# Eight expert tiles of the first five token tiles run while the last two token tiles are routed

### Which function is being tuned?

```python
x = x + xattn(layernorm(x), ctx_512, ...)          # 16 heads, 64 keys
h = layernorm(x)
logits = einsum('bsh,eh->bse', h, router_w) + expert_bias
scores = softmax(logits)
top_w, top_idx = top_k(scores, 4)
top_w = top_w / sum(top_w)
act = silu(h @ gate_proj[e]) * (h @ up_proj[e])    # 256 -> 224
x = x + sum over the 4 experts of top_w * (act @ down_proj[e])
```

### Which lines change?

With five token tiles scattered, the count of each of the first eight experts is raised to at least 128, and the first 128 rows of each of these experts become one of eight fixed expert tiles. These eight are put by hand between the attention of the last token tile, the routing of the last two, and the tables. The tables now describe the tiles from the ninth on. The exponent of the router's weights is taken as e to the power x on GpSimd instead of on ScalarE, and VectorE sums it. The expert phase uses PSUM banks 0 to 5, where transposes have one bank each instead of two; banks 6 and 7 stay with the routing. Five matmuls on zeros ahead of the expert phase are gone.

```diff
+PH = 8
+SEEN = 5
+NT = (B * S * TOPK + PH * P - E) // P + E
...
+            def scattered(n):
+
+                for k in range(XB):
+                    sp.wait_ge(sent[k], 16 * TOPK * len(range(k, n, XB)))
...
+            for t in range(T - 1):
+                store(t)
+            scattered(SEEN)
+            for j in range(UN):
+                load(0, j, j * CAP)
+            store(T - 1)
+            for j in range(UN, PH):
+                load(0, j, j * CAP)
+
+            scattered(T)
+            sp.wait_ge(tab_ready, 4)
+            used = tiles_used(mybir.EngineType.SP)
+            load(PH // UN, 0, first_rows(mybir.EngineType.SP, PH, 1)[0])
+            with sp.Fori(PH // UN, SURE) as q:
...
+            def top(t):
+                if no_tile(t):
+                    return
+                gp.wait_ge(setup, 5)
+                gp.wait_ge(rt, 6 * t + 2)
+                if positive(t):
+                    gp.wait_ge(xtra, 4 * t)
+                gp.tensor_tensor(X4[:, :], NAT[:, :], D4[:, :], ALU.pow).then_inc(top_exp, 1)
+
+            def place(t, ks=range(TOPK)):
...
-            for t in range(T + 1):
-                rstd2(t)
-                place(t - 1)
+            for i in range(1, T):
+                top(i - 2)
+                rstd2(i - 1)
+                place(i - 2)
+            top(T - 2)
+            rstd2(T - 1)
+            place(T - 2, range(0, TOPK // 2))
+            top(T - 1)
+            place(T - 2, range(TOPK // 2, TOPK))
+            place(T - 1)
 
             gp.wait_ge(x1_stored, 16 * T)
             gp.wait_ge(zeroed, 16)
-
-            gp.wait_ge(tab_ready, 3)
-            used = tiles_used(mybir.EngineType.Pool)
...
+            for k in range(PH):
+                steps(0, (k,))
+            gp.wait_ge(tab_ready, 4)
+            used = tiles_used(mybir.EngineType.Pool)
+            with gp.Fori(PH // UN, SURE) as q:
...
-                act.activation(D4[:, :], D4[:, :], ACT.Exp, accum_out=S4[:, :]).then_inc(top_exp, 1)
...
+                if isinstance(g, int) and g < PH:
+                    act.activation(IDX[:, j % UN:j % UN + 1], XG[:, j % UN, D + E:XR], ACT.Copy).then_inc(idx_ready, 1)
+                    return
...
+            rows_t(0, 0)
+            latent(T - 1, 0)
+            latent(T - 1, 1)
+            xt2(T - 2)
+            for k in range(PH):
+                steps(0, (k,))
+                if k == 1:
+                    xt2(T - 1)
+            act.wait_ge(tab_ready, 4)
+            act.wait_ge(mask_ready, 1)
+            used = tiles_used(mybir.EngineType.Activation)
+            with act.Fori(PH // UN, SURE) as q:
...
+                dve.tensor_reduce(S4[:, :], X4[:, :], AX.X, ALU.add).then_inc(xtra, 1)
...
+                if t == SEEN - 1:
+                    dve.wait_ge(rk_read, t + 1)
+                    dve.tensor_tensor(RUN[:, :], RUN[:, :], FLOOR, ALU.max).then_inc(floored, 1)
...
+            weight(0, 0, 0)
+            weight(0, 1, 1)
+            router(T - 2)
+            product(0, 0)
+            residual(T - 1)
+            weights(T - 2)
+            norm2(T - 1)
+            tally(T - 2)
+            weight(0, 2, 2)
+            product(0, 1)
+            weight(0, 3, 3)
+            router(T - 1)
+            product(0, 2)
+            weigh(0, 0)
+            weights(T - 1)
+            tally(T - 1)
+            weight(0, 4, 4)
+            product(0, 3)
+            weigh(0, 1)
+            tiles_of_experts()
+            weight(0, 5, 5)
+            product(0, 4)
+            weigh(0, 2)
+            first_rows_of_tiles()
+            weight(0, 6, 6)
+            product(0, 5)
+            weigh(0, 3)
+            tables()
+            weight(0, 7, 7)
+            product(0, 6)
+            weigh(0, 4)
+            dve.wait_ge(tab_ready, 4)
+            used = tiles_used(mybir.EngineType.DVE)
+            weight(0, 8, experts(mybir.EngineType.DVE, PH, 1)[0])
+            product(0, 7)
+            weigh(0, 5)
+            with dve.Fori(PH // UN, SURE) as q:
...
-            for _ in range(5):
-                pe.matmul(bank[7][:, 0:D], ZERO[:, 0:P], ZERO[:, :], start=True, stop=True)
-            pe.wait_ge(tab_ready, 3)
...
-                    last = pe.transpose(bank[j % 2][:, c * P:(c + 1) * P], XG[:, j % UN, c * P:(c + 1) * P], IDN)
+                    last = pe.transpose(bank[0][:, c * P:(c + 1) * P], XG[:, j % UN, c * P:(c + 1) * P], IDN)
...
-                    last = pe.transpose(bank[4 + j % 2][0:FH, c * P:(c + 1) * P], AC[:, j % 2, c * FH:(c + 1) * FH], IDN)
+                    last = pe.transpose(bank[1][0:FH, c * P:(c + 1) * P], AC[:, j % 2, c * FH:(c + 1) * FH], IDN)
...
-                    last = pe.matmul(bank[6 + j % 2][:, 0:D], ACT_T[:, j % 2, c, :],
+                    last = pe.matmul(bank[4 + j % 2][:, 0:D], ACT_T[:, j % 2, c, :],
...
+            def fore(k):
+                turn(0, k + 1)
+                gate_up(0, k, k)
+
+            def aft(k):
+                turn_act(0, k - 1)
+                down(0, k - BEHIND, k - BEHIND)
+
+            turn(0, 0)
+            route(T - 2)
+            fore(0)
+            logits(T - 2)
+            for q in range(NP):
+                project(T - 1, q)
+            fore(1)
+            aft(1)
+            pe.wait_ge(x1_done, T)
+            ranks(T - 2)
+            route(T - 1)
+            fore(2)
+            logits(T - 1)
+            aft(2)
+            fore(3)
+            ranks(T - 1)
+            aft(3)
+            fore(4)
+            aft(4)
+            fore(5)
+            aft(5)
+            tables()
+            fore(6)
+            aft(6)
+            fore(7)
+            aft(7)
+            pe.wait_ge(tab_ready, 4)
+            used = tiles_used(mybir.EngineType.PE)
+            with pe.Fori(PH // UN, SURE) as q:
```

More of the change, by code:

```diff
@@ L2 @@
+import math
 from contextlib import ExitStack
@@ L38 @@
 NOWHERE = 8192
-C_IDN, C_ROPE_C, C_ROPE_S, C_HALF, C_IOTA, C_STEP, C_UPTO, C_G, C_GP, C_TRI, C_END = (
-    int(v) for v in np.cumsum([0, P, DC, DC, 2, E, E * T, E * E, 1, 1, P]))
+C_IDN, C_ROPE_C, C_ROPE_S, C_HALF, C_IOTA, C_STEP, C_UPTO, C_G, C_GP, C_FLOOR, C_BASE, C_TRC, C_TRI, C_END = (
+    int(v) for v in np.cumsum([0, P, DC, DC, 2, E, E * T, E * E, 1, 1, E, E, E, P]))
 def build(nc, x, ctxd, const, wqrp, wkrb, kcqT_a, kcqp_b, wq, kckv, woT, rwT, bias, wgu, wd, out):
@@ L67, in build @@
         GROW = CN[:, C_GP:C_GP + 1]
+        FLOOR = CN[:, C_FLOOR:C_FLOOR + E]
+        BASE = CN[:, C_BASE:C_BASE + E]
+        TRC = CN[:, C_TRC:C_TRC + E]
         KR = sb("KR", [P, B, DC])
@@ L113, in build @@
         W4 = sb("W4", [P, TOPK])
+        X4 = sb("X4", [P, TOPK])
+        NAT = sb("NAT", [P, TOPK])
         S4 = sb("S4", [P, 1])
@@ L128, in build @@
         CUM = sb("CUM", [P, E, E])
+        CS = sb("CS", [P, E])
         CI = sb("CI", [P, E])
@@ L178, in build @@
         sent = [sem(f"sent{k}") for k in range(XB)]
-        padded, mask_ready = sem("padded"), sem("mask_ready")
+        padded, mask_ready, floored = sem("padded"), sem("mask_ready"), sem("floored")
         acc_done, part_in = [sem("even_done"), sem("odd_done")], [[sem(f"part{a}{c}") for c in range(CH)] for a in range(2)]
@@ L255, in _ @@
             sp.dma_start(BI[:, :], bias).then_inc(ld["router"], 16)
-            sp.wait_ge(setup, 4)
+            sp.wait_ge(setup, 5)
             sp.dma_start(rows[0:ROWS, :].rearrange("(e c) i -> c e i", c=CAP)[0:P, :, :],
@@ L266, in _, with store @@
             sp.dma_start(odd.rearrange("(t p) i -> p t i", p=P), ZERO[:, :].unsqueeze(1).to_broadcast([P, T, D])).then_inc(zeroed, 16)
-            for t in range(T):
+            def store(t):
                 sp.wait_ge(x1_done, t + 1)
                 sp.dma_start(out[t * P:(t + 1) * P, :], X[:, t, :]).then_inc(x1_stored, 16)
[L272 to L275, removed]
+            def scattered(n):
+                for k in range(XB):
+                    sp.wait_ge(sent[k], 16 * TOPK * len(range(k, n, XB)))
             def load(q, j, row):
@@ L289, in steps @@
                     load(q, k + 1, row)
-            load(0, 0, first_rows(mybir.EngineType.SP, 0, 1)[0])
-            steps(0, range(UN))
-            with sp.Fori(1, SURE) as q:
+            for t in range(T - 1):
[11 more added lines that the diff above has]
+            with sp.Fori(PH // UN, SURE) as q:
                 steps(q, range(UN))
@@ L312, in _ @@
             gp.memset(CB[:, :, :, :], 0.0).then_inc(cb_zero, 1)
+            gp.memset(NAT[:, :], math.e).then_inc(setup, 1)
             gp.memset(PADR[:, 0:D + E], 0.0).then_inc(setup, 1)
@@ L345, in place @@
                 gp.wait_ge(place_done, t + 1)
-                for k in range(TOPK):
+                for k in ks:
                     gp.indirect_dma_start(out=rows, out_offset=bass.IndirectOffsetOnAxis(ap=PLACE[:, t % XB, k:k + 1], axis=0),
                                           in_=XE[:, t % XB, :], in_offset=None).then_inc(sent[t % XB], 16)
```

(130 more changed lines are left out.)

13 lines of the change are left out of this document (2 added, 11 removed).

### What does the profiler show before the change?

The page is one execution under the profiler, slowest core; times in us unless marked ns, Lnnn a source line. Parts: engine busy times, 40 slices in busy tenths (PEclk is TensorE's granted clock), DMA queues, the critical chain, the costliest instruction groups (busy, mean ns, idle before and its releaser), DMA issues.

```text
span 286.1 us, 6919 instructions
## 1 busy us (share of the span) xinstructions
PE 241.0 (84%) x2020; PEld 173.7 (61%) x2021; DVE 118.8 (42%) x404; ACT 129.8 (45%) x512; POOL 104.6 (37%) x92
## 2 busy tenths in 40 slices
PE   8688989999999999561779899999999999999200
PEld 6678677888887888241535565666565665656100
DVE  0635525376576585666212243342332333423203
ACT  2443658778688686603023343443433433434000
POOL 2250000006345154357301544644545545546500
PEclk9899999999999999996669999999999999999955
DMA  7999999999221121122221435555444445364476
GB/s 252 401 415 388 295 366 427 323 266 303 95 83 59 42 99 40 59 97 80 83 74 40 78 63 89 83 76 98 79 66 88 72 78 95 63 99 70 49 208 247
DMA packets 22361, 42.83 MB, mean 150 GB/s; under 512 B 3664, under 2 KB 17104, under 8 KB 21840
## 3 DMA queue, kind: packets, MB, share of 16 engines
q1 hardware_dynamic: 13456, 29.75, 31.7%
q0 software_dynamic: 7152, 8.68, 18.3%
q10 hardware_dynamic: 1728, 4.07, 3.9%
HBM read 28.30 MB, written 15.11 MB: 152 GB/s over the span
## 4 chain that ended last, share of the span: by engine, by line
PE 58%; DMA 20%; DVE 7%; ACT 6%; issue 3%; ACTq 2%; POOL 1%; SPq 1%; POOLq 0%; DVEq 0%
PE bank L1126 18%; PE bank L967 9%; DMA XN<-rows 8%; PE bank L1150 7%; PE bank L1022 5%; DMA KVD<-ctxd 5%; ACT WORK L467 4%; PE bank L1115 4%; PE bank L985 3%; PE bank L995 3%; PE bank L1008 3%; DMA odd<-WORK,IDX 2%; DMA out<-WORK,IDX 2%; PE bank L1139 2%; DVE WORK L651 1%
## 5 line engine op out<-in xcount | busy, mean ns | idle before, releaser
L1126 PE MATMUL bank<-WGU,XN 128*128 x156 | 69.8, 571 | 0.0
L373 POOL DMA_INDIRECT out<-WORK,IDX x20 | 31.2, 1558 | 47.0 <-DVE WORK L842 42.9
L347 POOL DMA_INDIRECT rows<-XE,PLACE x32 | 31.8, 994 | 34.3 <-DVE PLACE L747 25.7
L1150 PE MATMUL bank<-STAGE,CA 112*128 x156 | 40.0, 379 | 0.0
L467 ACT ACTIVATE WORK<-bank,NM 128x64 f32<-128x64 f32 x128 | 38.1, 352 | 3.3 <-DVE NM L641 3.2
L373 POOL DMA_INDIRECT odd<-WORK,IDX x19 | 29.5, 1553 | 25.6 <-DVE WORK L842 21.2
L1126 PEld LDWEIGHTS bank<-WGU,XN 128*128 128x128 f32 x156 | 27.5, 197 | 17.6 <-issue 15.4
L556 ACT ACTIVATE WORK<-bank 128x224 f32<-128x224 f32 x39 | 13.9, 358 | 49.3 <-PE bank L1126 49.3
L832 DVE TENSOR_TENSOR WORK<-WORK,bank 128x224 f32<-128x224 f32 x39 | 15.1, 387 | 47.9 <-ACT WORK L556 47.9
L403 ACT ACTIVATE XN<-bank 128x256 f32<-128x256 f32 x40 | 15.4, 384 | 35.5 <-PE bank L1115 35.5
L1022 PE MATMUL bank<-N,WORK 128*128 128x256 f32 x128 | 31.2, 389 | 0.3 <-ACT WORK L403 0.3
(11 more groups left out here) (126 smaller groups left out, 301.3 us busy)
## 6 DMA issues: line engine op xcount, KB each, us to landing
WGU<-wgu SPq DMA_DIRECT2D x1, 7168.0 KB, 28.4
XN<-rows SPq DMA_DIRECT2D x40, 136.5 KB, 2.5
STAGE<-wd SPq DMA_DIRECT2D x1, 3584.0 KB, 33.6
rows<-PADR SPq DMA_DIRECT2D x1, 2184.0 KB, 24.8
STAGE<-wq SPq DMA_DIRECT2D x4, 512.0 KB, 14.8
STAGE<-woT SPq DMA_DIRECT2D x2, 1024.0 KB, 19.8
WORK<-kcqT_a SPq DMA_DIRECT2D x2, 512.0 KB, 9.2
X<-x ACTq DMA_DIRECT2D x2, 512.0 KB, 8.8
```

The costliest lines, as they stand in the source:

```text
L347: gp.indirect_dma_start(out=rows, out_offset=bass.IndirectOffsetOnAxis(ap=PLACE[:, t % XB, k:k + 1], axis=0), in_=XE[:, t % XB, :], in_off ...
L373: gp.indirect_dma_start(out=out if j % 2 == 0 else odd, out_offset=bass.IndirectOffsetOnAxis(ap=IDX[:, j % UN:j % UN + 1], axis=0), in_=YW ...
L1126: last = pe.matmul(bank[2 + j % 2][:, 0:2 * F], XGT[:, j % 2, c, :], WGU[:, bass.ds(e, 1), c, :].rearrange("p a f -> p (a f)"), start=(c = ...
L1150: last = pe.matmul(bank[6 + j % 2][:, 0:D], ACT_T[:, j % 2, c, :], WD[:, bass.ds(e, 1), c, :].rearrange("p a f -> p (a f)"), start=(c == 0 ...
```

### How long did it take before?

| what | before |
|---|---|
| median of 3 runs | 290.02 us |
| the profiled execution, its own time | 288.26 us |
| its span | 286.1 us |
| mean granted TensorE clock | 0.938 |
| TensorE busy | 241.0 us (84%) |
| VectorE busy | 118.8 us (42%) |
| ScalarE busy | 129.8 us (45%) |
| GpSimd busy | 104.6 us (37%) |
| expert tiles (matmuls of line 1126, 4 each) | 39 |

### Did it help?

Change in run time: -4.4%.

The changed kernel took 277.32 us in the median of 4 runs (275.80 to 280.49), against 290.27 us before (4 runs). The ratio is 0.956, with a 95% interval of 0.947 to 0.965: 13 us faster. 39 expert tiles run, as before: the matmuls of gate and up, 4 for a tile, are 156 in both profiles.

The account below looks back on a forecast made before the run. TensorE was taken to bound the expert phase and to starve before it. From 290 us, 17 us (18 gained less 1 for late adds) came off and 2 for padding went on: 275 us, range 268 to 283.

Parts of the forecast that it names:

- The gain at the ninth gate: Eight tiles, 24 us of TensorE, fill its wait before the ninth tile: 153.2 at best against 171.2, 18 us gained.
- late adds: GpSimd's adds follow the last scatter; with four buffers the fifth to eighth tiles wait for them, 1 us lost.
- The last scatter: In the router chain, expert work on VectorE delays GpSimd's last scatter from 138.28 to about 142.
- Padding: Early experts under 128 rows after five token tiles are padded, adding half a tile to one, 2 us.
- The power on GpSimd: Router's exponent moved to GpSimd: costs little, since attention is bound by TensorE; no size given.

### Why was the prediction right, and which of its steps missed?

**The main cause.** The kernel is 13 us faster because TensorE works on eight expert tiles where it had waited for the last routing. In 126:142 it was busy 7.0 of 16 us before, at a granted clock of 0.81 and then 0.55, and 14.9 us after, at 1.00. The turn ahead of the ninth tile's gate moved from 171.17 to 155.28. With four such tiles instead of eight the kernel took 285.67 us. With none of them, but with the power on GpSimd, fewer PSUM banks and no matmuls on zeros, it took 294.25 us where before gave 291.17. So the gain is that of the early tiles, and eight bring more than four. More than eight were not run.

**The gain at the ninth gate** was forecast as 18 us less 1 us for late adds. In the profiles it is 15.9 us, so the mechanism and nearly its size were right.

**The last scatter** of rows was put at about 142, where it had started at 138.28 before. It started at 142.79.

**What holds up the ninth tile.** The prediction had the fifth to eighth tiles wait for GpSimd's adds, which stand behind the scatters, because four buffers are in use, and took 1 us for it. The reason was right; the tile and the size were not. The early tiles did not wait, as TensorE was busy 14.9 of 16 us. The ninth tile's load did: the last scatter had landed at 145.27, the first add landed at 147.90, and only then could the fifth tile's index be copied out of its buffer and the load into that buffer begin, at 148.43. In two other kernels, with four early tiles and with eight buffers, the first load began 1.1 us after the last scatter had landed, so here it could have begun at 146.4: about 2 us for the adds, an estimate. TensorE had finished what it may do at 147 and stood idle for 3.7 us. In the rest of this hole the last rows were still on their way, by scatter and load, and the adds have no part in it. A kernel with eight buffers took 272.2 us instead of 277.6, but its hole was 3.56 us long in the profile: there one of the 16 parts of the last scatter landed 1.55 us behind the others, at 147.03, while the DMA engines moved a packet of 16 KB of instructions (144.27 to 145.76).

After the hole the clock fell from 1.00 to 0.50, from 151.94 to 155.36, and one gate and up took 2.31 us for 1.67. By the Trainium skill (TensorE: Matmul & The Clock Gate, Part 1) the clock gate has two levels, 1.2 and 2.4 GHz; by that rule the mean granted clock of 0.79 in 150:158 is a mean over a stretch that has both, and 2.31 us is a group that began at the higher level and ended at the lower. The trace agrees: it records no other levels than 0.5 and 1.0, and the four matmuls took 0.54, 0.54, 0.81 and 0.95 us.

**Padding.** One half to one extra tile, 2 us, was taken off the gain. None came: gate and up have 156 matmuls, 39 tiles, as before. This term was 2 us too high.

**The end of the kernel** was left out of the sum, and there the sum missed most. The change raised the bound on expert tiles from 47 to 55, to allow for padding, and with it the loops from 12 to 14 rounds of four slots. 39 tiles run, so 16 slots instead of 8 only test and branch. On GpSimd this took 7.8 us from the last add's landing (259.02) to its closing DRAIN (266.80), where it took 3.7 us before. The DRAIN itself lasts 5.87 us, and GpSimd is done at 272.67, though the last store has landed by 268.11. Before, the two ends were 0.8 us apart (285.90 and 285.11). With the loops set back to 12 rounds the changed kernel took 271.3 us, and its stretch from last add to end went from 18.7 to 15.0 us. The kernel before with 14 rounds took 292.2 us where it took 289.8 with 12. So the change gives back 3.5 us at the end that the prediction had counted as gained.

The Trainium skill (Perfetto Trace Analysis, section Sequencer Loop) says that control instructions are executed by the engine's own sequencer, in microcode. The trace agrees in so far as the empty slots hold GpSimd back with no busy time shown: 7.8 us for 16 slots and 3.7 us for 8, about 0.5 us each.

**The sum.** 290 - 17 + 2 gave 275 us, and 277.3 us were measured, inside the range. It is partly luck that it came so near: two misses cancelled for the most part, 2 us too much for padding and 3.5 us too little for the end. Up to the end of the expert phase, without padding, the gain was 16.7 us in the profiles where 17 us had been forecast.

**The power on GpSimd** was said to cost little because attention is bound by TensorE. That argument missed the last token tiles, where the router is the critical path. In a kernel that had the rest of the change without the early tiles, the last power waited 2.9 us behind four scatters, each of which holds GpSimd for about 1 us. In the change itself it was put after two of them and started within 0.5 us of the start of its operand's step (134.53 and 134.99). It still held GpSimd for 1.04 us ahead of the last six scatters, of which the last began at 142.79, 4.5 us later than before and 0.8 later than forecast. The Trainium skill (DMA: Bandwidth & Descriptors, section SWDGE vs HWDGE vs iDMA) says that for a DMA issued from GpSimd one of its cores computes the descriptors in software. The trace agrees: 0.96 to 1.04 us of GpSimd for a scatter and 1.56 us for an add, against 0.33 us of SyncE's queue for a load of gathered rows.

### What carries over to other kernels?

Where the matrix engine waits for a decision about all of the data, look for work that a part of the data already settles, and fill the wait up to the moment at which the decision is back; what stays unfilled up to there is lost. Look then at what the next load waits for: a small queue of adds on another engine can hold the buffer that it needs. When a change raises the bound of a loop with skipped slots, look at what the slots cost on the engine that ends last: they show in no busy row. An engine that issues indirect DMAs is a queue of about 1 us a piece (here 0.96 to 1.04 us of GpSimd for a scatter, 1.56 for an add), so a small step of the critical path that is moved to it must be placed by hand.

### What did the runs show of the hardware that was not expected?

- GpSimd closes the program with a DRAIN of 5.87 us, the same in all eight profiles. VectorE's lasts 0.73 to 0.80 us, ScalarE's 0.15 us, SyncE's 0.01 us. So GpSimd has to be through with its program some 6 us ahead of the last store, or it sets the end.
- An empty slot of a loop, two tests and branches on a register, costs GpSimd 0.44 to 0.50 us here (8 slots in 3.70 and 4.02 us, 16 slots in 7.78, 7.14 and 7.00 us).
- In three of eight profiles one of the 16 parts of the last scatter landed 1.6 to 1.8 us behind the others, and in each of the three the DMA engines moved a packet of 16 KB of instructions at that time. In the other five no such packet fell there and the parts came together.
- The granted clock at 118:126 was 1.00 in five profiled executions and 0.53 to 0.69 in three, of the kernel before with 14 rounds, of the changed one and of the rest alone. TensorE had waited 1.7 us just ahead of that in all eight. At the lower clock the last projection took 5.68 and 5.86 us instead of 3.70 where it fell on it.
